# Top-k attention stage: the second half of a tile moved one pipeline step later, with a new order on TensorE and ScalarE

## The edit

The half behind the softmax works on tile n-2 in place of n-1 (modulation on n-3, the turned tile on n-4), and the loops run one step longer. V gets a fourth buffer. On PE the transposed product now opens the step, then stand the transpose of x, the context, the projections, the film product, the turning product and the scores. On ACT the order is film, copy of the transposed product, copy of x transposed, copy of the context, exponentials, copies of the projections, copy of the turned tile, exponentials of the chosen ones. On POOL the diagonal stands behind the layer norm. On DVE the reciprocal stands behind the maxima of round 1, no longer ahead of them.

```diff
-    V = s.lanes("V", [TC, D], n=3)
+    V = s.lanes("V", [TC, D], n=4)
...
 # GpSimd
-                d, e = n - 1, n - 2
-                if has(d):
-
-                    at(pool, R.recip_ready, d)
-                    if d >= 1:
-                        at(pool, R.attnT_psum, d - 1)
-                    pool.tensor_tensor(diag[:], core.ident[:].unsqueeze(1).to_broadcast([T, H, T]),
-                                       rz[d % 2][:].unsqueeze(2).to_broadcast([T, H, T]), ALU.mult).then_inc(R.diag_ready, 1)
+                r, d, e = n - 1, n - 2, n - 3
                 if has(e):
...
                     pool.tensor_tensor(xn[:], xn[:], bet[:], ALU.add).then_inc(R.offset, 1)
                     at(pool, R.offset, d)
+                if has(r):
+
+                    at(pool, R.recip_ready, r)
+                    if r >= 1:
+                        at(pool, R.attnT_psum, r - 1)
+                    pool.tensor_tensor(diag[:], core.ident[:].unsqueeze(1).to_broadcast([T, H, T]),
+                                       rz[r % 2][:].unsqueeze(2).to_broadcast([T, H, T]), ALU.mult).then_inc(R.diag_ready, 1)
...
-            for n in range(-2, B + 3):
+            for n in range(-2, B + 4):
 # TensorE
-                f, d, w = n + 1, n - 1, n - 3
+                f, d, w = n + 1, n - 2, n - 4
+                if has(d):
+
+                    at(pe, R.diag_ready, d)
+                    if d >= 3:
+
+                        at(pe, turned, d - 3)
+                    for h in range(H):
+                        last = pe.matmul(aT_ps, P[d % 2][:, h, :], diag[:, h, :], start=h == 0, stop=h == H - 1)
+                    last.then_inc(R.attnT_psum, 1)
                 if has(f):
...
                     pe.transpose(xT_ps, tile(X, f), core.ident[:]).then_inc(R.xT_psum, 1)
-                if has(w):
-
-                    at(pe, R.y_ready, w)
-                    if w >= 1:
-                        at(pe, turned, w - 1)
-                    pe.matmul(turn_ps, core.anti[:], tile(Y, w), start=True, stop=True).then_inc(turn_psum, 1)
+                if has(d):
+                    at(pe, R.attnT_ready, d)
+                    pe.matmul(cT_ps, V[d % 4][:], aT[:], start=True, stop=True).then_inc(R.c_psum, 1)
                 if has(f):
                     at(pe, R.xT_ready, f)
...
                     pe.matmul(v_ps, cs[f % 2][:], wv[:], start=True, stop=True).then_inc(R.proj_psum, 1)
+                if has(d):
+                    at(pe, R.c_ready, d)
+                    if d >= 1:
+                        at(pe, R.film_out, d - 1)
+                    pe.matmul(film_ps, cT[:], wf[:], start=True, stop=True).then_inc(R.film_psum, 1)
+                if has(w):
+
+                    at(pe, R.y_ready, w)
+                    if w >= 1:
+                        at(pe, turned, w - 1)
+                    pe.matmul(turn_ps, core.anti[:], tile(Y, w), start=True, stop=True).then_inc(turn_psum, 1)
+                if has(f):
                     at(pe, R.qk_ready, f, 2)
...
                     last.then_inc(R.scores_psum, 1)
-                if has(d):
-
-                    at(pe, R.diag_ready, d)
...
-                    pe.matmul(film_ps, cT[:], wf[:], start=True, stop=True).then_inc(R.film_psum, 1)
 # ScalarE
-                f, d, e, w = n + 1, n - 1, n - 2, n - 3
+                f, d, e, w = n + 1, n - 2, n - 3, n - 4
+                if has(e):
+                    at(act, R.film_psum, e)
...
+                    act.activation(film[:], film_ps[:, 0:2 * D], ACT.Identity, scale=tmask[:, e:e + 1]).then_inc(R.film_ready, 1)
+                    act.activation(tile(FO, e), film_ps[:, 2 * D:4 * D], ACT.Identity, scale=tmask[:, e:e + 1]).then_inc(R.film_out, 1)
+                if has(d):
+                    at(act, R.attnT_psum, d)
+                    act.activation(aT[:], aT_ps, ACT.Copy).then_inc(R.attnT_ready, 1)
                 if has(f):
                     at(act, R.xT_psum, f)
                     act.activation(xT[:], xT_ps, ACT.Copy).then_inc(R.xT_ready, 1)
...
+                if has(d):
+                    at(act, R.c_psum, d)
+                    act.activation(cT[:], cT_ps, ACT.Copy).then_inc(R.c_ready, 1)
+                if has(n):
+                    at(act, R.negmax, n)
...
+                    for h in range(H):
+                        act.activation(ex[:, h, :], scores[:, h, :], ACT.Exp, bias=nmx[n % 2][:, h:h + 1], scale=scale).then_inc(R.exp_ready, 1)
                 if has(f):
                     at(act, R.proj_psum, f)
...
                     act.activation(kT[:], k_ps, ACT.Copy).then_inc(R.qk_ready, 1)
-                    act.activation(V[f % 3][:], v_ps, ACT.Copy, scale=1.0 / H).then_inc(R.v_ready, 1)
...
+                    act.activation(V[f % 4][:], v_ps, ACT.Copy, scale=1.0 / H).then_inc(R.v_ready, 1)
                 if has(w):
                     at(act, turn_psum, w)
                     act.activation(tile(Y, w), turn_ps, ACT.Copy).then_inc(turned, 1)
-                if has(d):
-                    at(act, R.attnT_psum, d)
-                    act.activation(aT[:], aT_ps, ACT.Copy).then_inc(R.attnT_ready, 1)
-                    at(act, R.c_psum, d)
-                    act.activation(cT[:], cT_ps, ACT.Copy).then_inc(R.c_ready, 1)
                 if has(n):
...
 # VectorE
-                    if has(d):
-                        reciprocal()
                     for q in range(1, ROUNDS):
                         largest(q)
+                        if q == 1 and has(d):
+                            reciprocal()
                         take(q)
```

More of the change, by code:

```diff
@@ L3092, in step @@
             def step(n):
-                f, d, e, w = n + 1, n - 1, n - 2, n - 3
-                if has(f):
-                    at(act, R.xT_psum, f)
-                    act.activation(xT[:], xT_ps, ACT.Copy).then_inc(R.xT_ready, 1)
+                f, d, e, w = n + 1, n - 2, n - 3, n - 4
                 if has(e):
@@ L3103, in step @@
                     act.activation(tile(FO, e), film_ps[:, 2 * D:4 * D], ACT.Identity, scale=tmask[:, e:e + 1]).then_inc(R.film_out, 1)
+                if has(d):
+                    at(act, R.attnT_psum, d)
+                    act.activation(aT[:], aT_ps, ACT.Copy).then_inc(R.attnT_ready, 1)
+                if has(f):
+                    at(act, R.xT_psum, f)
+                    act.activation(xT[:], xT_ps, ACT.Copy).then_inc(R.xT_ready, 1)
+                if has(d):
[3 more added lines that the diff above has]
+                    at(act, R.negmax, n)
+                    if n >= 1:
+                        at(act, R.kept, n - 1)
+                    for h in range(H):
+                        act.activation(ex[:, h, :], scores[:, h, :], ACT.Exp, bias=nmx[n % 2][:, h:h + 1], scale=scale).then_inc(R.exp_ready, 1)
                 if has(f):
```

## The computation

```python
Q = (x_text @ Wq).reshape(Bb, Tt, H, DH)                 # H = 4, DH = 32
K = (x_vision @ Wk).reshape(Bb, Gg, H, DH)
scores = jnp.einsum('bthd,bghd->bhtg', Q, K) / np.sqrt(DH)
scores = jnp.where(vision_mask[:, None, None, :], scores, -jnp.inf)
topv, topi = jax.lax.top_k(scores, K_TOP)                # K_TOP = 32
probs = jax.nn.softmax(topv, axis=-1)
attn = jnp.zeros_like(scores).at[bi, hi, ti, topi].set(probs)
attn_mean = attn.mean(axis=1)
V = x_vision @ Wv
c_t = jnp.einsum('btg,bgd->btd', attn_mean, V) * text_mask[..., None]
x = layernorm(x_text, g_norm_in, b_norm_in)
scale_in, shift_in = jnp.split(c_t @ W_film_in + b_film_in, 2, axis=-1)
x = x * (1.0 + mod_gate * scale_in) + mod_gate * shift_in
y = s4d(x, ...)                                          # the stage behind this one
scale_out, shift_out = jnp.split(c_t @ W_film_out + b_film_out, 2, axis=-1)
```

## The kernel as it stood

| | |
|---|---|
| time, median of 3 | 2218.56 us (2210.21 to 2253.33) |
| profiled execution, its own time | 2214.62 us |
| span of its slowest core (core 1) | 2212.8 us |
| spans of the 8 cores | 2163.2 to 2212.8 us |
| whole span, busy: PE, DVE, ACT, POOL | 70%, 58%, 35%, 35% |
| 330 to 650 us, busy of 320 us: PE, DVE, ACT, POOL | 240.04, 242.74, 140.05, 169.46 us |
| 330 to 650 us, granted TensorE clock, mean | 0.56 of full speed |

### Profiler output for the unedited kernel

One profiled execution on the slowest core, in us unless ns is written; L12 is line 12 of the kernel. 1 busy time (PEld: TensorE's weight loads), 2 busy tenths in 40 slices (PEclk: granted clock), 3 DMA queues, 4 the chain that ended last, 5 costly groups with the idle time before them and its releaser, 6 DMA issues. The chain is left out here.

```text
span 2212.8 us, 36242 instructions; the slowest of 8 cores (2163.2 to 2212.8 us)
## 1 busy us (share of the span) xinstructions
PE 1544.6 (70%) x12476; PEld 1212.4 (55%) x12476; DVE 1279.5 (58%) x4569; ACT 779.7 (35%) x2165; POOL 763.7 (35%) x1068
## 2 busy tenths in 40 slices
PE   5989947777775764964448787764693764768668
PEld 4777735555553554942236666554592553556446
DVE  2577778777755645759944444546381945342332
ACT  2445534444443211632322333223460123323242
POOL 1799845555544423532321111111535010010300
PEclk9999965555567665986656767775795886877679
DMA  3000023210012035320020000009432002003000
GB/s 80 2 2 2 3 43 62 44 24 6 6 19 90 1 26 38 52 55 10 10 75 29 6 5 6 5 2 77 83 69 53 1 10 88 1 20 94 1 1 6
DMA packets 90390, 66.67 MB, mean 30 GB/s; under 512 B 28360, under 2 KB 84160, under 8 KB 89952
## 3 DMA queue, kind: packets, MB, share of 16 engines
q1 hardware_dynamic: 82160, 51.57, 13.2%
q0 software_dynamic: 5168, 11.91, 3.1%
q10 hardware_dynamic: 2880, 0.86, 0.2%
HBM read 52.49 MB, written 11.83 MB: 29 GB/s over the span
## 5 line engine op out<-in xcount | busy, mean ns | idle before, releaser
L440 POOL TENSOR_TENSOR L1x_ss<-L1x_ss,neghalf 128x2 f32<-128x2 f32 x32 | 22.6, 706 | 240.2 <-DVE L1x_ss L804 240.2
L3167 DVE MATCH_REPLACE8 topk_W<-topk_m,topk_W 128x120 f32<-128x120 f32 x384 | 98.3, 267 | 0.0
L1267 DVE TENSOR_REDUCE L0self_mpad<-L0self_bank 128x8 f32<-128x1024 f32 x64 | 75.3, 1219 | 29.1 <-PE L0self_bank L1096 29.1
L487 PE MATMUL L1x_bank<-L1x_q,L1x_k 32*120 32x128 f32 x1024 | 80.8, 304 | 0.3 <-ACT L1x_q L700 0.3
L1204 ACT ACTIVATE L0self_PT<-L0self_bank 128x1024 f32<-128x1024 f32 x64 | 65.5, 1024 | 41.6 <-PE L0self_bank L1111 41.6
L3161 DVE MAX8 topk_m<-topk_W 128x8 f32<-128x120 f32 x384 | 79.0, 267 | 0.0
L3007 POOL TENSOR_TENSOR topk_diag<-ident,topk_rz 128x512 f32<-128x512 f32 x32 | 33.2, 1039 | 124.1 <-DVE topk_rz L3172 124.1
L853 DVE COPY L1x_k<-L1x_bank 128x480 f32<-128x480 f32 x32 | 21.1, 658 | 95.0 <-PE L1x_bank L578 95.0
L1111 PE MATMUL L0self_bank<-L0self_mT,L0self_sel 32*128 32x128 f32 x1024 | 74.6, 284 | 0.8 <-DVE L0self_mT L1282 0.4
L3086 PE MATMUL topk_bank<-topk_wf,topk_cT 128*128 128x512 f32 x64 | 66.4, 1141 | 11.7 <-ACT topk_cT L3125 11.7
L487 PEld LDWEIGHTS L1x_bank<-L1x_q,L1x_k 32*120 32x120 f32 x1024 | 67.6, 199 | 11.8 <-issue 7.1
(11 more groups left out here) (848 smaller groups left out, 4926.4 us busy)
## 6 DMA issues: line engine op xcount, KB each, us to landing
toeplitz<-s4d_kernel SPq DMA_DIRECT2D x8, 1024.0 KB, 9.3
L2experts_table<-in_L_experts SPq DMA_DIRECT2D x8, 514.5 KB, 7.9
L3experts_table<-in_L_experts SPq DMA_DIRECT2D x8, 514.5 KB, 8.3
L0ffn_W<-in_L_experts_w SPq DMA_DIRECT2D x1, 4096.0 KB
L1ffn_W<-in_L_experts_w SPq DMA_DIRECT2D x1, 4096.0 KB
L0ffn_finished<-L0ffn_z SPq DMA_DIRECT2D x9, 256.0 KB
L1ffn_finished<-L1ffn_z SPq DMA_DIRECT2D x9, 256.0 KB
L0ffn_rows<-X SPq DMA_DIRECT2D x1, 2048.0 KB, 32.4
```

Source lines behind the costliest of these rows:

```text
L487: last = pe.matmul(scores[0:K, j, c * T:(c + 1) * T], k4[rows, c, :], q4[rows, c, :], start=True, stop=True)
L1267: dve.tensor_reduce(mpad[half][:, own, 0:4], scores[:, own, :].rearrange("t j (c k) -> t j c k", k=T), AX.X, ALU.max).then_inc(max_ready[h ...
L3167: dve.match_replace(W[:, h, :], m8[n % 2][:, q, h, :], W[:, h, :] if q else scores[:, h, :], TAKEN).then_inc(R.taken, 1)
```

## Timing with the edit

Change in run time: -3.2%.

The changed kernel takes 2148.88 us (median of 4, 2141.14 to 2151.6) against 2220.31 us of the kernel before (median of 4, 2210.21 to 2253.33). The ratio is 0.9681, 95% interval 0.9627 to 0.9736: a gain of 71 us, between 59 and 83. Each median includes one execution in a slower state of the chip, while all ratios here are of the other executions alone.

The account below looks back on a forecast made before the run. No engine full; PE, ACT and VectorE waiting in a ring bound the step. Saving 1.6 us in 31 steps, 50 us, less 3 us for depth, nets 47 us: 2215 to 2168 us, range 2148 to 2200.

Parts of the forecast that it names:

- the step could shrink: Four-engine stage: with the waits of PE and VectorE behind other work, a step falls from 10.0 us to 8.4 us.
- the gain reaches the end: No other engine hides the stage and later stages wait for its outputs, so the net 47 us should show in the time.
- the deeper pipeline: One more step of pipeline, and the last tile's diagonal behind older tiles' work on GpSimd: an estimated 3 us back.
- VectorE's term: VectorE in a low-clock step: period 10.71 us less 2.69 us wait at the reciprocal leaves 8.0 us.
- VectorE as a member of the ring: PE, ACT and VectorE wait for each other; VectorE stops at the reciprocal for ACT's sums, 2.69 us of a low-clock step.
- PE's term: PE in a low-clock step: 10.71 us less 2.5 us idle leaves 8.2 us.
- the size of the step: New step taken as 8.4 us against 10.0 us: 1.6 us in each of 31 steps, 50 us.
- loss by coupling: PE at 8.2 us and VectorE at 8.0 us, nearly tied and passing scores to each other, were taken as 8.4 us.
- The rival that did not come: ACT's new order closes a new ring, old length plus 0.5 us: 31 steps cost 16 us, about 2235 us; no separate chance.

## Review

### Why the gain was forecast, and why it came out larger

**The main cause.** Before the change, PE and ACT went round a ring in each step: the transposed product, ACT's copy, context, copy, film product, transpose, copy, projections, copies and exponentials, scores, and then the next transposed product. Each engine takes its instructions in order, so PE idled at three hand-overs of a step: in 330 to 650 us 50.6 us ahead of the scores and 11.7 us each ahead of context and film product, 2.5 us a step. For the largest of these the profile names no engine ("issue"), but the program lets the scores start only behind ACT's exponentials of the tile before, which read the PSUM space that the new scores overwrite. In all 29 of these waits PE went on 0.10 us behind the last of these exponentials, as here, where they end at 480.50 + 1.13 = 481.63 us:

```profile
480.50 1.13 ACT L3117 ACTIVATE topk_ex<-topk_bank,topk_nmx 128x120 f32<-128x120 f32 x4
...
481.73 0.80 PE L3067 MATMUL topk_bank<-topk_vbias,ones 1*128 1x120 f32 x8 [1.74 <-issue]
```

The new order on PE and ACT puts the transpose between product and context, the projections between context and film product, and film and turning product between projections and scores; ACT makes the exponentials ahead of the copies of the projections. The ring is open, and the step falls from 10.03 us to VectorE's own work, 7.92 us. With the extra step of distance kept but the old order on PE and ACT, the step was 10.02 us and the kernel took 2217.69 us, against 2216.65 us of the kernel before in the same series (ratio 1.0023, 1.0004 to 1.0043). The whole change has 0.9681 (0.9627 to 0.9736). So the order is needed and the extra step alone gains nothing; whether the order would gain without the extra step, and which of the moves within it is worth how much, was not tried.

**Right: the step could shrink, and the gain reaches the end.** The forecast of 2168 us (2148 to 2200) took the waits of PE and VectorE out of the step, 1.6 us in each of 31, gave 3 us back for the deeper pipeline, and let the net 47 us show in the time. The measured 2148.88 us lie 0.9 us inside the lower end of that range, as the new step was forecast too long (below). The stage became 64.0 us shorter, of 67.3 us between the two profiled spans and 71 us (59 to 83) between the medians.

**Right: VectorE's term.** A period of 10.71 us less 2.69 us of wait gave 8.0 us of work; its period is now 7.92 us, with 59.37 of 60 us busy.

**Wrong: VectorE as a member of the ring.** The forecast saw PE, ACT and VectorE wait for each other, VectorE by its stop at the reciprocal. That stop was only spare time. With the reciprocal of the old kernel asked for behind the maxima of round 2, the wait there fell from 26.9 to 1.5 us in 120 us and turned up, 23.8 us in all, as waits for the exponentials and the scores; the kernel took 2221.51 us, 1.0022 of the time before (0.9994 to 1.005). With a whole round of maxima left out of the old kernel the step was 10.07 us, as long as ever. The sum did not suffer only because VectorE's 8.0 us of work bound the new step either way; that is luck and not the forecast mechanism, and the later reciprocal earned nothing by itself.

**Wrong: PE's term, and the size of the step.** The forecast priced PE at the low clock, 8.2 us a step, called it nearly tied with VectorE's 8.0 us and took 8.4 us for the pair. It set this against the average step of 10.0 us, though the 10.71 us behind the 8.2 us were a long step: with the old pipeline full, steps took 9.34 to 10.78 us. The average step less the same waits is 10.03 - 2.5 = 7.5 us on PE, and no tie. And PE needs still less once it waits less: its busy time per step went from 45.29/60 x 10.03 = 7.6 us at a granted clock of 0.56 to 46.02/60 x 7.92 = 6.1 us at 0.72, for the same products per tile. With one round of maxima left out of the changed kernel, PE kept up with 6.19 us a step. So there is no tie and no loss by coupling: the term was 8.4 - 7.92 = 0.48 us too large, 15 us in 31 steps. The 3 us forecast for the deeper pipeline, for which no row stood, came to 1.6 us: from the last masked exponentials to the first convolution it was 650.3 - 635.6 = 14.7 us and is 586.8 - 570.5 = 16.3. These two and the rounding of 10.03 to 10.0 lead from the forecast 47 us to the stage's 64; the last 7 us to the medians' 71 lie within the interval and are put down to nothing.

**The rival that did not come.** The forecast feared a new ring on ACT, as the copy of the turned tile now stands ahead of the sums and the exponentials ahead of the projection copies. Such waits are there (in 330 to 600 us ACT waited 19.1 us for the turning product, in 23 tiles, and PE 10.9 us for the copy of K, in 10), but VectorE, full, waited for none of them. The 2235 us given for that case were a little high by its own terms: 2215 + 16 = 2231 us, or 2234 with the deeper pipeline.

The Trainium skill, in "Perfetto Trace Analysis", section "Identifying the Most-Contended Engine", calls the engine with the highest occupancy the one to optimize first, and for VectorE occupancy a fair measure of the distance to its limit. In the old stage VectorE was busy 242.74 of 320 us, the most of all engines if only just ahead of PE's 240.04, and taking a quarter of its rounds away changed nothing; in the new one, at 59 of 60 us, the same cut took 1.73 us off the step. Here the measurement decides: the rule held once the engine was full, and not while it was at three quarters.

### What to carry to other kernels

When no engine of a software pipeline is full, follow the in-order hand-overs of one step round until they close: the ring that closes sets the step, and taking work off an engine whose waits lie beside that ring gains nothing, as with VectorE here. Where two engines hand one tile back and forth, give each hand-over other work of the same engine to stand behind; moving a stage one step later was worth nothing here without that order. To see whether an engine bounds a step, take a piece of its work away and look whether the step follows.

### What the runs showed of the hardware

PE's granted clock rose as the step got shorter. With the same products per tile, its mean on the slowest core in 460 to 520 us was 0.56 at 10.03 us a step, 0.72 at 7.92 us and, with a round of maxima left out of the changed kernel, 0.85 at 6.19 us (0.5 is the lower of the clock's two levels, 1.2 GHz, and 1.0 the higher, 2.4 GHz). PE's busy time was 45.29, 46.02 and 45.93 of 60 us, so its time per step fell from 7.6 to 6.1 and 4.7 us (45.93/60 x 6.19). The step alone does not fix the clock: in the same stretch of the changed kernel the eight cores, all at 7.92 us a step, had 0.70 to 0.80, with 46.69 to 40.96 us busy. The PE cost of 8.2 us read from a low-clock step with waits was here an upper bound for the stage without them. The Trainium skill, in "TensorE: Matmul & The Clock Gate", section "What's actually happening", says that the default state is throttled and that activity releases it; these three clocks agree.
